# Pair sums of a three-layer interaction network from 96 stacked rows, regrouped through DRAM

## The diff under test

The pair sums of the first 126 tiles are made anew. A tile's 128 rows are taken as four quarters of 32 rows (two samples each). For each quarter, the weights are x2's high part, again its high part, and its low part, stacked in 96 rows; the streamed operand is a block diagonal of x's high, low and high parts in 96 rows by 2 samples x 40. One matmul of 80 columns then gives what three matmuls of 320 columns gave for these samples, and four make a tile. To get the quarters into the right rows, x2's two parts are written to DRAM and read back by three DMAs a tile; x's parts go through DRAM likewise, and six DMAs a step place the diagonal, instead of 16. The pair sums of a tile stand five chunks later in TensorE's order (ahead of chunk 9 instead of chunk 4), and their saving from PSUM likewise. The last two tiles keep the old form. The load of x for a step (2304 KB) is cut into three, and issued in three tiles. Eight matmuls on zeros instead of five open the kernel. The second layer's weights are rounded one place earlier on ScalarE, and all of the third output but its last 128 samples is stored ahead of the end.

```diff
-WARM, WARM_TAIL = 5, 6
+WARM, WARM_TAIL = 8, 6
...
-PAIR_AT, SAVE_AT, SPLIT_AT, XN_AT = 4, 6, 6, 4
-R_FROM, R_CHUNKS = CHUNKS + 8, 6
+PAIR_AT, SAVE_AT, SPLIT_AT, XN_AT = 9, 0, 6, 4
+R_FROM, R_CHUNKS = 2 * CHUNKS + 2, 6
...
+QUARTERS = 4
+QUARTER = P // QUARTERS
+QUARTER_B = TILE_B // QUARTERS
+STACK = 3
+STACKED = NTILES - 2
...
-        diag_h = [sb(f"diag_h{p}", [P, TILES, TILE_B, JX], F32R) for p in range(2)]
-        diag_l = [sb(f"diag_l{p}", [P, TILES, TILE_B, JX], F32R) for p in range(2)]
+        diag = [sb(f"diag{p}", [P, QUARTER_B, QUARTERS, TILES, JX], F32R) for p in range(2)]
+        diag_h = sb("diag_h", [P, NTILES - STACKED, TILE_B, JX], F32R)
+        diag_l = sb("diag_l", [P, NTILES - STACKED, TILE_B, JX], F32R)
+        stack = [sb(f"stack{p}", [P, QUARTERS, HID], F32R) for p in range(2)]
...
-        DIAG_LOADS = 16 * 2 * TILE_B
+        DIAG_LOADS = 16 * STACK * QUARTER_B
+        STACK_LOADS = 16 * STACK
+        X_LOADS = 16 * 3
...
+            def put_xn(g):
+                sp.wait_ge(s_xnl, g + 1)
+                if g > 0:
+                    sp.wait_ge(s_diag[(g - 1) % 2], DIAG_LOADS * ((g - 1) // 2 + 1))
+                for part, rows in enumerate((xn_h, xn_l)):
+                    sp.dma_start(xn_parts[part], rows[:, :, :].bitcast(F32)).then_inc(s_xn_parts, 16)
             def place_diag(g):
-                sp.wait_ge(s_xnl, g + 1)
-                for diag, parts in ((diag_h, xn_h), (diag_l, xn_l)):
-                    for b in range(TILE_B):
+                sp.wait_ge(s_xn_parts, 32 * (g + 1))
+                if g > 1:
+                    sp.wait_ge(s_pair, TILES * (g - 1))
+                for over, part in enumerate((0, 1, 0)):
+                    for b in range(QUARTER_B):
+                        row = over * QUARTER + b * EMB
+                        quarters = xn_parts[part].rearrange("(q b d) t j -> b d q t j", b=QUARTER_B, d=EMB)
+                        sp.dma_start(diag[g % 2][row:row + EMB, b, :, :, :].bitcast(F32),
+                                     quarters[b]).then_inc(s_diag[g % 2], 16)
+            def place_last(bs):
+                for rows_of, parts in ((diag_h, xn_h), (diag_l, xn_l)):
+                    for b in bs:
                         rows = slice(b * EMB, (b + 1) * EMB)
-                        sp.dma_start(diag[g % 2][rows, :, b, :].bitcast(F32),
-                                     parts[rows, :, :].bitcast(F32)).then_inc(s_diag[g % 2], 16)
+                        sp.dma_start(rows_of[rows, :, b, :].bitcast(F32),
+                                     parts[rows, TILES - (NTILES - STACKED):TILES, :].bitcast(F32)
+                                     ).then_inc(s_diag_last, 16)
+            def put_x2(tile):
+                par = tile % 2
+                sp.wait_ge(s_x2h, tile + 1)
+                if tile >= 2:
+                    sp.wait_ge(s_stack[par], STACK_LOADS * (tile // 2))
+                sp.dma_start(x2_parts[par, 0], x2_h[par][:, :].bitcast(F32)).then_inc(s_x2_parts[par], 16)
+                sp.wait_ge(s_x2l, tile + 1)
+                sp.dma_start(x2_parts[par, 1], x2_l[par][:, :].bitcast(F32)).then_inc(s_x2_parts[par], 16)
+            def place_stack(tile):
+                par = tile % 2
+                sp.wait_ge(s_x2_parts[par], 32 * (tile // 2 + 1))
+                if tile >= 2:
+                    sp.wait_ge(s_pair, tile - 1)
+                for over, part in enumerate((0, 0, 1)):
+                    sp.dma_start(stack[par][over * QUARTER:(over + 1) * QUARTER, :, :].bitcast(F32),
+                                 x2_parts[par, part].rearrange("(q r) h -> r q h", r=QUARTER)
+                                 ).then_inc(s_stack[par], 16)
...
-            for g in range(NSTEPS):
-                if g + 2 < NSTEPS:
-
-                    sp.wait_ge(s_out0, g + 1)
-                    load_x(g + 2, 0, XSLOTS, s_x[g % 2])
-                if g == 0:
-                    sp.dma_start(w2_s[:, :, :].rearrange("p j h -> p (j h)"), w2).then_inc(s_w2, 16)
-                if g + 1 < NSTEPS:
-                    if g > 0:
-
-                        sp.wait_ge(s_dve, TILES * ND * g)
-                        sp.wait_ge(s_act, TILES * NA * g)
+            sp.wait_ge(s_out0, 1)
+            load_x(2, 0, XSLOTS, s_x[0])
+            sp.dma_start(w2_s[:, :, :].rearrange("p j h -> p (j h)"), w2).then_inc(s_w2, 16)
+            load_xn(1)
+            put_xn(0)
+            place_diag(0)
+            for tile in range(STACKED):
+                g, t = (tile + 1) // TILES, (tile + 1) % TILES
+                put_x2(tile)
+                place_stack(tile)
+                if g > 0 and g + 2 < NSTEPS and t < 3:
+                    if t == 0:
+                        sp.wait_ge(s_out0, g + 1)
+                    load_x(g + 2, 3 * t, 3 * t + 3, s_x[g % 2])
+                if g > 0 and g + 1 < NSTEPS and t == 0:
+                    sp.wait_ge(s_dve, TILES * ND * g)
+                    sp.wait_ge(s_act, TILES * NA * g)
                     load_xn(g + 1)
-                    if g == 0:
-                        place_diag(0)
-                    else:
-
-                        sp.wait_ge(s_pair, TILES * g)
+                if g + 1 < NSTEPS and t == 2:
+                    put_xn(g + 1)
+                if g + 1 < NSTEPS and t == 3:
                     place_diag(g + 1)
-
+                if g + 1 == NSTEPS and t in (0, 1):
+                    place_last(range(t * TILE_B // 2, (t + 1) * TILE_B // 2))
+            done = BATCH - GROUP_B
+            sp.wait_ge(s_out2, NGROUPS - 1)
+            sp.dma_start(out[2][:, 0:done], out2[:, 0:done]).then_inc(s_store, 16)
             sp.wait_ge(s_last, 1)
             sp.dma_start(out[0], out0[:, :]).then_inc(s_store, 16)
             sp.wait_ge(s_out1, NGROUPS)
             sp.dma_start(out[1], out1[:, :]).then_inc(s_store, 16)
             sp.wait_ge(s_out2, NGROUPS)
-            sp.dma_start(out[2], out2[:, :]).then_inc(s_store, 16)
-            sp.wait_ge(s_store, 48)
+            sp.dma_start(out[2][:, done:BATCH], out2[:, done:BATCH]).then_inc(s_store, 16)
+            sp.wait_ge(s_store, 64)
...
-            def pair_sums(tile):
-                par, t = tile // TILES % 2, tile % TILES
-                if t == 0:
-                    pe.wait_ge(s_diag[par], DIAG_LOADS * (tile // TILES // 2 + 1))
-                pe.wait_ge(s_x2l, tile + 1)
+            def pair_free(tile):
                 if tile > 0:
                     pe.wait_ge(s_pair_sb, tile)
                 if tile > 0 and tile % GROUP_TILES == 0:
                     pe.wait_ge(s_out2, tile // GROUP_TILES)
+            def pair_sums(tile):
+                g, t = tile // TILES, tile % TILES
+                if t == 0:
+                    pe.wait_ge(s_diag[g % 2], DIAG_LOADS * (g // 2 + 1))
+                pe.wait_ge(s_stack[tile % 2], STACK_LOADS * (tile // 2 + 1))
+                pair_free(tile)
+                rows = STACK * QUARTER
+                for q in range(QUARTERS):
+                    last = pe.matmul(pair_ps[:, q * QUARTER_B:(q + 1) * QUARTER_B, :],
+                                     stack[tile % 2][0:rows, q, :], diag[g % 2][0:rows, :, q, t, :],
+                                     start=True, stop=True)
+                last.then_inc(s_pair, 1)
+            def pair_sums_last(tile):
+                t = tile - STACKED
+                if t == 0:
+                    pe.wait_ge(s_diag_last, 16 * 2 * TILE_B)
+                pe.wait_ge(s_x2l, tile + 1)
+                pair_free(tile)
                 split_matmul(pair_ps[:, :, :], x2_h[tile % 2][:, :], x2_l[tile % 2][:, :],
-                             diag_h[par][:, t, :, :], diag_l[par][:, t, :, :], True, True).then_inc(s_pair, 1)
+                             diag_h[:, t, :, :], diag_l[:, t, :, :], True, True).then_inc(s_pair, 1)
...
-            pair_sums(NTILES - 2)
+            pair_sums_last(NTILES - 2)
             for _ in range(WARM_TAIL):
                 pe.matmul(z[:, :], x1_h[0][:, 0:P], w1_h[:, 0:CJ, :], start=True, stop=True)
-            pair_sums(NTILES - 1)
+            pair_sums_last(NTILES - 1)
...
             def round_x2(tile):
                 act.wait_ge(s_x2, tile + 1)
                 if tile >= 2:
-                    act.wait_ge(s_pair, tile - 1)
+                    act.wait_ge(s_x2_parts[tile % 2], 32 * (tile // 2))
...
-                if t >= 4:
-                    round_w1(t - 4)
+                if t >= 3:
+                    round_w1(t - 3)
             act.wait_ge(s_consts, 3 * 16)
-            round_w1(ZT - 4)
+            round_w1(ZT - 3)
             round_x1(0)
-            for q in range(ZT - 3, CHUNKS):
+            for q in range(ZT - 2, CHUNKS):
...
-                    if c == SAVE_AT and tile >= 2:
-                        if tile == 2:
+                    if c == SAVE_AT and tile >= 3:
+                        if tile == 3:
                             act.wait_ge(s_w1l, len(POOL_W1))
```

(35 more changed lines are left out.)

## What the kernel has to compute

```python
X0 = embedded_features                     # (1024, 39, 16), float32
Xi = X0
for W, b in ((W0, b0), (W1, b1), (W2, b2)):
    Wr = W.reshape(128, 39, Xi.shape[1])
    Xi = jnp.einsum('hjk,bjd,bkd->bhd', Wr, X0, Xi) + b[None, :, None]
    res.append(Xi.sum(axis=2))             # sum over the 16 values of d
return jnp.concatenate(res, axis=1)
```

## The kernel as it stood

| | us |
|---|---|
| median of 3 runs | 1168.17 (1168.06 to 1169.96) |
| profiled execution, own time | 1170.1 |
| its span in the trace | 1168.3 |
| TensorE busy (weight loads beside them) | 1152.8 (961.8) |
| VectorE busy | 999.8 |
| GpSimd busy | 992.2 |
| ScalarE busy | 942.4 |

### One profiled run, no edit

The page is one execution under the profiler, slowest core; times in us unless marked ns, Lnnn a source line. Parts: engine busy times, 40 slices in busy tenths (PEclk is TensorE's granted clock), DMA queues, the critical chain, the costliest instruction groups (busy, mean ns, idle before and its releaser), DMA issues.

```text
span 1168.3 us, 21566 instructions
## 1 busy us (share of the span) xinstructions
PE 1152.8 (99%) x5472; PEld 961.8 (82%) x5472; DVE 999.8 (86%) x2987; ACT 942.4 (81%) x3135; POOL 992.2 (85%) x1067
## 2 busy tenths in 40 slices
PE   7999999999999999999999999999999999999998
PEld 4788888888888888888888888888888888888887
DVE  6999986999879997799978999799997999969984
ACT  5888886888868887788868888588985888858873
POOL 5899996999969998699977999689996999969994
PEclk8999999999999999999999999999999999999999
DMA  8322220222202222112222212222112222112001
GB/s 314 152 88 91 91 91 5 89 88 90 91 17 79 88 89 91 61 40 84 88 88 91 62 36 88 87 91 90 57 41 85 90 91 90 36 57 90 10 6 55
DMA packets 53612, 92.44 MB, mean 79 GB/s; under 512 B 42608, under 2 KB 46960, under 8 KB 49264
## 3 DMA queue, kind: packets, MB, share of 16 engines
q1 hardware_dynamic: 52912, 90.54, 22.3%
q10 hardware_dynamic: 576, 0.53, 0.1%
HBM read 84.21 MB, written 1.57 MB: 73 GB/s over the span
## 4 chain that ended last, share of the span: by engine, by line
PE 95%; POOL 2%; SPq 1%; DMA 1%; ACT 1%; DVE 0%; issue 0%; POOLq 0%; DVEq 0%; ACTq 0%
PE y L309 24%; PE y L307 24%; PE y L308 24%; PE third L358 6%; PE x_ps L307 4%; PE x_ps L309 4%; PE x_ps L308 4%; PE third L307 2%; PE third L308 2%; PE third L309 2%; POOL acc_a L693 1%; SPq L260 1%; DMA xa<-x_all 1%; PE x_ps L320 1%; POOL w_l L718 1%
## 5 line engine op out<-in xcount | busy, mean ns | idle before, releaser
L693 POOL TENSOR_TENSOR acc_a<-acc_a,prod 128x512 f32<-128x512 f32 x508 | 664.9, 1309 | 102.4 <-ACT prod L446 67.9
L446 ACT ACTIVATE prod<-y,xn 128x128 f32<-128x128 f32 x2032 | 584.5, 379 | 156.1 <-PE y L309 142.7
L581 DVE SCALAR_TENSOR_TENSOR acc_d<-y,xn,acc_d 128x128 f32<-128x128 f32 x2192 | 621.5, 342 | 70.0 <-PE y L309 65.1
L307 PE MATMUL y<-w_h,x_h 128*128 128x512 f32 (+1 forms) x1280 | 501.7, 392 | 1.7 <-DVE x_l L555 1.6
L309 PE MATMUL y<-w_h,x_l 128*128 128x512 f32 (+1 forms) x1280 | 498.2, 389 | 0.0
L308 PE MATMUL y<-w_l,x_h 128*128 128x512 f32 (+1 forms) x1280 | 496.9, 388 | 0.0
L309 PEld LDWEIGHTS y<-w_h,x_l 128*128 128x128 f32 x1280 | 240.8, 188 | 50.5
L307 PEld LDWEIGHTS y<-w_h,x_h 128*128 128x128 f32 x1280 | 241.5, 189 | 46.8 <-DVE x_l L555 1.9
L308 PEld LDWEIGHTS y<-w_l,x_h 128*128 128x128 f32 x1280 | 241.8, 189 | 46.3
L446 ACT ACTIVATE acc_a<-y,xn 128x128 f32<-128x128 f32 x512 | 146.9, 375 | 37.9 <-PE y L309 33.2
L416 ACT ACTIVATE z_h<-z 128x512 fp32r<-128x512 f32 (+1 forms) x220 | 135.2, 614 | 3.9 <-DVE z L536 1.9
(11 more groups left out here) (56 smaller groups left out, 751.4 us busy)
## 6 DMA issues: line engine op xcount, KB each, us to landing
xa<-x_all SPq DMA_DIRECT2D x30, 2304.0 KB, 8.7
diag_h<-xn_h SPq DMA_DIRECT2D x256, 10.0 KB, 1.8
diag_l<-xn_l SPq DMA_DIRECT2D x256, 10.0 KB, 1.8
xn<-x_row SPq DMA_DIRECT2D x32, 80.0 KB, 8.3
w_s<-w SPq DMA_DIRECT2D x1, 2496.0 KB, 15.8
pair<-w SPq DMA_DIRECT2D x9, 256.0 KB, 10.3
xa<-x_all SPq DMA_DIRECT2D x2, 1024.0 KB, 11.7
xa<-x_all SPq DMA_DIRECT2D x2, 768.0 KB, 9.7
```

The source lines that it names most:

```text
L307: pe.matmul(out_, w_h, m_h, start=start, stop=False)
L446: last = act.activation(dst[:, s, :], y[bank][:, s, :], ACT.Copy, scale=xn[g % 2][:, t, CJ * c + s:CJ * c + s + 1])
L581: step = dve.scalar_tensor_tensor(out=acc, in0=y[bank][:, s, :], scalar=x, in1=acc if f else b1_row[:, :], op0=ALU.mult, op1=ALU.add)
L693: return pool.tensor_tensor(out_, in0, in1, ALU.add)
```

## A guess before measuring

The prediction took TensorE, busy for 1152.8 of 1168.3 us, to bound the kernel. Its sum was 1168 - 9 (pair sums) + 3 (late stacks) - 4 (start and end) = 1158 us, range 1139 to 1180.

## Timing with the edit

Run time went up by 24.2%.

The changed kernel takes 1453.07 us (median; 1447.77 to 1455.98) against 1169.0 us before: 1.2422 times as long, 95% interval 1.2409 to 1.2436. It is slower by 284 us.

A forecast was written before the change was run, and what follows sets the result against it.

The forecast's parts named there:

- Faster pair sums: Pair sums on TensorE: four 80-column matmuls at about 0.09 us, 0.36 us a tile instead of 0.435, 9 us less.
- The bound that the prediction worked out from the unhidden load: Pair sums: if every narrow matmul waits for a weight load of about 0.105 us, 0.42 us a tile, only 2 us gained.
- its discount for start-up: Pair sums: part of the 0.105 us load may be start-up a stream doesn't pay, so about 0.09 us each.
- Late stacks: Stacks by two DMA trips arrive 4.9 us after x2's low half against about 4.5 us of matmuls; 3 us allowed.
- The start and the end: Eight opening matmuls on zeros fill most of 2.96 us idle; smaller last store, no early diag wait: 4 us less.
- The strongest way to a slower kernel: Pair sums: loads can't overlap the short matmul ahead, 0.141 us each, 0.565 us a tile, 16 us more, about 1184 us.

## Afterwards

### Why the prediction was wrong

The forecast was 1158 us, 1139 to 1180 at most, faster; the kernel took 1453 us.

**The main cause is a step that the prediction left out: where the three pieces of x's load stand in SyncE's order.** The change issues the third piece behind the stack of a tile whose x2 is finished late in the step, and ScalarE's copy of x's plain rows, which needs the first piece alone and stands ahead of the last tile of the step, waits for all three. The prediction had no term for this wait. ScalarE stopped there 30 times for 7.7 us each, 230.5 us together, and TensorE behind it for 209 us. With the copy made to wait for the first piece alone, and all else left, the kernel took 1178.5 us: 275 of the 284 us are this wait and what follows from it. With the late pieces put alone into the kernel before, it took 1357.2 us. With the pieces issued one tile earlier, and the waits left, it took 1181.8 us. The prediction said nothing of the load's pieces; the diff and the timeline of before would have given the stop: the load was issued 21 us ahead of the copy, and a piece issued after the low half of the step's second x2 comes too late for it: GpSimd started on this low half at 437.3 us, and the copy started at 436.8.

**The lower clock behind a stop was left out too.** Behind one such stop, at 540 us of the span, the granted clock was 0.50, and matmuls started 0.43 instead of 0.23 us apart for almost 6 us. TensorE was busy for 1223.4 us in the changed kernel and for 1159.1 us with the copy waiting for the first piece alone, 64 us less. So the price of 29 stops of TensorE was their length and about 2.2 us more for each (64/29).

**Faster pair sums (9 us less) were the mis-sized term: 0.** The prediction took 0.09 us for each of four matmuls of 80 columns, 0.36 us a tile against 0.435. The trace shows 0.36 us from the first to the next chunk's start, but the step from that chunk's first matmul to its second is then 0.08 to 0.09 us longer; its load too comes in the row of loads 0.11 us apart. Measured up to that second matmul, the four take 0.45 us a tile (0.62 less 0.17), not 0.36. With four narrow matmuls alone in the kernel before (on rows other than the wanted ones), the time was 1.0013 (1.0004 to 1.0022) times that of before. The bound that the prediction worked out from the unhidden load (0.105 us each, 0.42 us a tile, 2 us gained) was nearly right; its discount for start-up was not. The Trainium skill, on the page "TensorE: Matmul & The Clock Gate", section "LDWEIGHTS (loading the stationary operand)", gives a load's time in ns as the columns of weights over 1.2, whatever the number of rows; for 128 columns an estimate by it is 107 ns. The trace agrees: loads of 96 rows and 128 columns start 0.11 us apart.

**Late stacks (3 us allowed) held.** TensorE's waits ahead of the narrow pair sums came to 1.5 us for stacks and 1.5 us that the profile calls issue. There the stops gave the stacks time, but without them, with the copy waiting for the first piece alone, the two came to 3.7 us. With x's load undivided they were 14 us and the kernel took 1190.1 us, so the cut of the load was of use for the stacks, and did its harm by its place.

**The start and the end held (4 us less).** Eight matmuls on zeros left 0.93 instead of 2.96 us of idle time. The first layer's matmuls that follow started 0.23 us apart where before it was 0.43 us (granted clock 1.00 from 14 to 17 us against 0.50), and the second layer's first matmul started at 22.13 instead of 23.37 us. The one wait of TensorE for the block diagonal of x, 1.4 us before, is gone. From the start of the last third-layer matmuls to the end of the span it was 11.4 instead of 12.4 us. That is 3.7 us together.

**The strongest way to a slower kernel was the wrong one.** Loads that can't overlap the short matmuls, 1184 us, were named; at 0.45 us a tile instead of the 0.565 reckoned for that case the loads did overlap, and the loss came from another engine's wait.

What stays open: without the stop the kernel is still 0.9% slower than before, where faster was forecast; that its 1178.5 us lies within the range owes to the range's width. Its trace shows VectorE waiting 18.2 us for the last piece of x, and 6 us more in gaps between the second layer's matmuls (12 against 6 us). With the load undivided VectorE's wait is gone and these gaps are 8 us, which fits, but that the one makes the other was not tried on its own.

### What to carry to other kernels

When a load is cut or moved, find every wait on its semaphore and what stands in the waiting engine's order ahead of it and behind it: an in-order engine that waits for the last piece, though it reads only the first, stops all that follows. Put a load that is needed at a fixed time ahead of work that waits for late results in the same issuing order. Count narrow matmuls with fresh weights by the distance of weight loads, up to the second matmul behind them, not by the starts of the narrow ones.

### What was not expected of the hardware

Four matmuls of 80 columns and three of 320 columns cost nearly the same here, 0.45 and 0.44 us: weight loads of 128 columns started 0.11 us apart, and 80 columns, an estimated 0.036 us by the 0.145 us of 320, are too short to hide one. And a stop of about 4 us on TensorE cost as much in lower clock (68 us more busy in 29 stops) as one of about 7 us (64 us in 29 stops).
